# Sandwich layer on eight cores: weight planes behind a gate, the last head's norms and signs moved, block 14 closed by two other engines

## Chip, cores and metric

One Trainium2 chip, all 8 cores. Each core computes one of the 8 batch entries by itself, with the same program. The time is that of the slowest core, in microseconds (us) on the device. Engines: TensorE (PE), VectorE (DVE), ScalarE (ACT), GpSimd (POOL), SyncE (SP, which here only issues DMAs).

## The reference

A layer of two parts, each wrapped in plain layer norms, on x of 2048 rows by 2048 columns per batch entry (H = 16 heads of D = 128):

```python
proj = x @ w_qkv; q, k, v = split(proj)
q, k = apply_rope(q), apply_rope(k)
q, k = layernorm(q, scale, bias), layernorm(k, scale, bias)   # over D, per head
a = tril((q @ k.T) ** 4)
out = (a / sum(a, -1)) @ v  ->  out @ w_out                      # attention part
...
bw = where(w >= 0, 1, -1) * mean(abs(w), axis=1)                 # feed-forward part
ffn = x @ bw.T + bias
...
x = x + _layernorm(attn(_layernorm(x)))
x = x + _layernorm(ffn(_layernorm(x)))
```

## The kernel before

**Stage A**, up to about 1050 us. After x has been normalised and transposed into LNXT, the heads are worked through by one list, `steps()` (L108), which every engine walks in the same order, doing its own part of each item. In round p of 1 to 17 the list interleaves, over 16 steps `m` of four quarters `q` each: the projection of head p (`qkv`), statistics and norms of head p-1 (`stats`, `norm`), and the causal attention of head p-2 (`s`: scores of a block of 512 queries and 128 keys; `pv`: product with the values; `epi`: division by the row sum, L666 and L673; `spill`: transposing the head's output and storing it to `attn_sc`). What is left of a round behind its last score block runs over into the next (`left`).

ACT squares each score block out of PSUM (L812), and squares it again (L817); the list of `squared_by_vector` (L76) gives some second squares of head 14 and three of four of head 15 to DVE (L660). POOL multiplies diagonal blocks with a triangle (L869). A `norm` item is two DVE instructions (L642) that write QN. For heads up to 14, `final` then has SyncE transpose QN into QFM and KFM by DMA (L932), and `gain` scales them on DVE (L654). Head 15 (round 16) has no projection beside it; there PE transposes QN itself in four `turn` items (L474), which DVE evicts and scales (L648), each before its place in the list is passed.

The feed-forward weight's rows come in 16 planes (`fwload`, L875), one per head. Four `fwsign` items turn a plane into signs (L684), absolute values (L687) and add these to ACC (L691) on DVE; `fwstore` stores the signs to `sgn_sc`. Two `alpha` items sum ACC over the partitions by float32 matmuls (L484; they wait for all 64 additions, `ala`), and DVE scales the result (L696). The output projection's weight comes in 16 planes (`wout`, L887) into LNXT, which the projection of head 15 has read by then. Every engine runs its part in order: an item that waits holds up all behind it on that engine.

**Stage B**, from about 1050 us, works on 16 blocks of 128 rows in the order of `row_steps()`: projection of block c with wout (`proj`, L501), then fp8 matmuls of block c-2 against the signs (`ffn`, L515), four PSUM banks of 512 columns each. It starts its loads (L891 to L899) and LN2C's writing when all of stage A has landed (`stage_a_over`, L348). DVE's order is `row_parts()` (L376). Per bank DVE multiplies with alpha (L740), adds the bias that now lies in ACC (L743) and takes statistics (L747). `factors` (L754 to L760) makes the norm's scale cm[3] and a shift cm[7]; ACT adds the shift to x in place (L836), and `close` is DVE's x = y * scale + x (L766), after which the block is stored (L911 by POOL, L974 by SyncE for the last block in four pieces). For the last two blocks the order is written out by hand: block 14's `close` stands ahead of block 15's fourth bank.

Of the kernel before, what the change touches and what calls it, by code (L numbers as in the profile page):

```python
# [11 lines left out]
AOT = mybir.AluOpType  # L12
# [5 lines left out]
H = 16  # L18
D = 128
MC = 16  # L20
# [87 lines left out]
def steps():  # L108

    left = []
    for p in range(1, H + 2):
        ua = list(attention_steps(p - 2)) if p >= 2 else []
        last = [k for k, (_, what) in enumerate(ua) if what[0] == "s"]
        if ua and p <= H:
            after = [what for _, what in ua[last[-1] + 1:]]
            ua = ua[:last[-1] + 1]
        else:
            after = []  # L120
        total = sum(weight for weight, _ in ua)
        done, ia, normed = 0.0, 0, 0
        if 1 <= p <= H:
            yield ("stats", p - 1, 0, 0)
        for m in range(MC):
            if 1 <= p <= H:
                while normed < min(MC, (m + 1) * (16 / 13 if p < H else 4)):
                    yield ("norm", p - 1, normed, 0)
                    normed += 1
                if m == 12 and p < H:  # L130
                    yield ("final", p - 1, 0, 0)
                if m == 15 and p < H:
                    yield ("gain", p - 1, 0, 0)
                if 2 <= m < 6 and p == H:
                    yield ("turn", p - 1, (m - 2) // 2, m % 2)
            for q in range(4):
                if p < H:
                    yield ("qkv", p, m, q)
                for _ in range(3 if m == 0 else 0):
                    if left:  # L140
                        yield left.pop(0)
                while ia < len(ua) and done <= total * (4 * m + q + 1) / 64:
                    done += ua[ia][0]
                    yield ua[ia][1]
                    ia += 1
            if m == 1 and 1 <= p and p + 1 < H:
                yield ("wload", p + 1, 0, 0)
            if m == 2 and p == 1:
                yield ("fwload", 0, 0, 0)
            if 8 <= m < 12 and 1 <= p <= H:  # L150
                yield ("fwsign", p - 1, m - 8, 0)
            if m == 4 and 1 <= p < H:
                yield ("fwload", p, 0, 0)
            if p == H - 1 and 1 <= m <= 11:
                yield ("wout", m - 1, 0, 0)
            if p == H + 1 and m in (4, 9):
                yield ("alpha", m // 5, 0, 0)
            if m == 14 and 1 <= p <= H:
                yield ("fwstore", p - 1, 0, 0)
        while ia < len(ua):  # L160
            yield ua[ia][1]
            ia += 1
        left = after
        if p == H - 1:
            for m in range(11, MC):
                yield ("wout", m, 0, 0)


def build_nc():
# [17 lines left out]
    with contextlib.ExitStack() as top:  # L187
# [122 lines left out]
        consts, ones = sem("consts"), sem("ones")  # L310
        xst, xag, xsd, xrc, xnm = sem("xst"), sem("xag"), sem("xsd"), sem("xrc"), sem("xnm")
        lnc, xtr, xev = sem("lnc"), sem("xtr"), sem("xev")
        qrg = sem("qrg")
        pq, t1s, t2s, vp, qr = sem("pq"), sem("t1s"), sem("t2s"), sem("vp"), sem("qr")
        qst, hst, hsd, qn, qf = sem("qst"), sem("hst"), sem("hsd"), sem("qn"), sem("qf")
        tq = sem("tq")
# [59 lines left out]
        def row_parts():  # L376

            for kind, c in row_steps():
                if kind == "proj":
                    yield ("proj", c, 0)  # L380
                elif c < MC - 2:
                    for nb in range(4):
                        yield ("bank", c, nb)
                    yield ("factors", c, 0)
                    yield ("close", c, 0)
            a, b = MC - 2, MC - 1
            for nb in range(4):
                yield ("bank", a, nb)
            yield ("bank", b, 0)
            yield ("factors", a, 0)  # L390
            yield ("bank", b, 1)
            yield ("bank", b, 2)
            yield ("close", a, 0)
            yield ("bank", b, 3)
            yield ("factors", b, 0)
            yield ("close", b, 0)
# [372 lines left out]
        def scalar_program(s):  # L769
# [50 lines left out]
            for kind, c in row_steps():  # L820
                if kind == "proj":
                    bm, om = BM[c % 5], OM[c % 2]
                    w.wait_ge(bag, c + 1)
                    s.activation(bm[:, 2:3], bm[:, 1:2], ACTF.Sqrt,
                                 bias=cp(C_EPS)).then_inc(bsd, 1)
                    w.wait_ge(oag, c + 1)
                    s.activation(om[:, 2:3], om[:, 1:2], ACTF.Sqrt,
                                 bias=cp(C_EPS)).then_inc(osd, 1)
                else:
                    cm, x = CM[c % 2], X[c % 5]  # L830
                    w.wait_ge(yag, c + 1)
                    s.activation(cm[:, 2:3], cm[:, 1:2], ACTF.Sqrt,  # L832
                                 bias=cp(C_EPS)).then_inc(csd, 1)
                    w.wait_ge(cst, 3 * c + 3)
                    for n, cols in pieces(c):
                        s.activation(x[:, cols], x[:, cols], ACTF.Identity,  # L836
                                     bias=cm[:, 7:8]).then_inc(xsh, 1)

        def gpsimd_program(g):
# [22 lines left out]
            for kind, h, a, b in steps():  # L862
# [8 lines left out]
                elif kind == "fwload":  # L871
                    kc = h
                    w.wait_ge(lnc, 16)
                    w.wait_ge(ala, 4 * (kc - 1))
                    g.dma_start(out=wc_plane(kc),  # L875
                                in_=fwt[kc * 128:(kc + 1) * 128, :]
                                ).then_inc(d_fw[kc % 2], 16)
                elif kind == "fwstore":
                    kc = h
                    w.wait_ge(sg, 4 * (kc + 1))  # L880
                    g.dma_start(out=sgn_h[kc * 128:(kc + 1) * 128, :],
                                in_=sg_plane(kc)).then_inc(d_fs[kc % 2], 16)
                elif kind == "wout":
                    w.wait_ge(pq, 240 + h + 1)
                    if h >= 11:
                        w.wait_ge(d_qk[1], 240)
                    g.dma_start(out=LNXT[:, h * E:(h + 1) * E],  # L887
                                in_=wout[h * 128:(h + 1) * 128, :]).then_inc(d_wo, 16)
# [11 lines left out]
            for kind, c in row_steps():  # L900
                if kind == "proj":
                    if c + 3 < MC:
# [3 lines left out]
                                                             [[H * 128, 128], [1, H * 128]])  # L906
                                    ).then_inc(d_ar[n % 3], 16)
                else:
                    if c < MC - 1:
                        w.wait_ge(fin, c + 1)  # L910
                        g.dma_start(out=out_h[c * 128:(c + 1) * 128, :], in_=X[c % 5][:]  # L911
                                    ).then_inc(d_out[c % 5], 16)
                    if c + 5 < MC:
# [6 lines left out]
        def sync_program(y):  # L920
# [49 lines left out]
                ).then_inc(d_l2[c % 3], 16)  # L970
            c = MC - 1
            for n, cols in pieces(c):
                w.wait_ge(fin, n + 1)
                y.dma_start(out=out_h[c * 128:(c + 1) * 128, cols], in_=X[c % 5][:, cols]  # L974
                            ).then_inc(d_last, 16)
            w.wait_ge(d_last, 64)
# [50 lines left out]
```

## Time and profile before

| | |
|---|---|
| median of 3 timed runs | 1512.87 us (1512.81 to 1514.31) |
| the profiled execution | 1508.59 us |
| its span, slowest core (core 7) | 1507.1 us; cores 1502.9 to 1507.1 |
| busy, core 7 | PE 1408.6, DVE 1166.1, ACT 787.7, POOL 194.6 us |

The page of the slowest core cuts the span into 40 slices of 37.7 us; a digit is the busy share in tenths (9: 90% or more), PEclk the granted clock of TensorE.

```profile
PE   2898999999999999999999999767999999999996
...
DVE  4968888887888888888888878755577777777777
ACT  3951777777777767777777777676000101001001
...
PEclk9999999999999999999999999879999999999998
DMA  9752352443533624615524447946833343342222
```

The dip in slices 26 to 28 is the handover from stage A to stage B.

### The profile page before, as it was taken

How to read it: one execution, taken by the hardware profiler on the slowest of the kernel's cores; microseconds unless marked ns; L12 is line 12 of the kernel's file. 1: busy time of each engine (PE TensorE's matmuls, PEld its weight loads, DVE VectorE, ACT ScalarE, POOL GpSimd, SP SyncE). 2: the span in 40 equal slices, each digit the busy share in tenths (PEclk: the TensorE clock that was granted, in tenths of full speed). 3: DMA queues.
4: the chain of work that ended last, by engine and by line, in shares of the span. 5: the costliest groups of instructions: out<-in, count | busy, mean ns of one | idle time of the engine just before them, and what ended most of it. 6: DMA issues, size and time to landing. Idle time of an engine off the chain costs nothing.

```text
span 1507.1 us, 31652 instructions; the slowest of 8 cores (1502.9 to 1507.1 us)
## 1 busy us (share of the span) xinstructions
PE 1408.6 (93%) x9256; PEld 809.4 (54%) x9256; DVE 1166.1 (77%) x3180; ACT 787.7 (52%) x1642; POOL 194.6 (13%) x390
## 2 busy tenths in 40 slices
PE   2898999999999999999999999767999999999996
PEld 1555666666666666666666666444444444444442
DVE  4968888887888888888888878755577777777777
ACT  3951777777777767777777777676000101001001
POOL 1110121110211111211111103211100000000000
PEclk9999999999999999999999999879999999999998
DMA  9752352443533624615524447946833343342222
GB/s 252 267 92 55 58 98 58 85 77 72 92 61 69 112 51 71 115 41 85 98 59 85 77 68 123 145 76 156 275 109 98 112 132 93 114 137 85 98 57 84
DMA packets 181734, 154.14 MB, mean 102 GB/s; under 512 B 164384, under 2 KB 164384, under 8 KB 173376
## 3 DMA queue, kind: packets, MB, share of 16 engines
q0 software_dynamic: 15840, 89.73, 26.0%
q1 hardware_dynamic: 165728, 62.40, 19.2%
q8 instruction: 80, 1.31, 0.3%
q14 instruction: 86, 0.70, 0.2%
HBM read 132.19 MB, written 29.36 MB: 107 GB/s over the span
## 4 chain that ended last, share of the span: by engine, by line
PE 57%; DVE 25%; issue 8%; DMA 5%; ACT 2%; SPq 1%; DVEq 1%; POOL 0%; ACTq 0%; POOLq 0%
PE P L408 23%; PE P L501 13%; PE P L515 12%; PE P L460 4%; PE P L443 4%; DVE QN L642 3%; DVE T L550 2%; DVE T L547 2%; DVE QST L574 2%; DVE QR L561 2%; DMA AFM<-xb 2%; DMA KFM<-QN 2%; DVE OUTH L673 2%; DVE XST L593 2%; DMA L2F<-LN2C 1%
## 5 line engine op out<-in xcount | busy, mean ns | idle before, releaser
L408 PE MATMUL P<-WH,LNXT 128*128 128x384 bf16 x4096 | 757.9, 326 | 23.9 <-ACT VPAD L776 11.1
L408 PEld LDWEIGHTS P<-WH,LNXT 128*128 128x128 bf16 x4096 | 394.4, 98 | 287.1 <-issue 40.9
L812 ACT ACTIVATE XB<-P 128x512 bf16<-128x512 f32 (+3 forms) x640 | 329.8, 521 | 13.8 <-PE P L443 11.7
L817 ACT ACTIVATE S4B<-XB 128x512 bf16<-128x512 bf16 (+3 forms) x379 | 219.5, 579 | 54.6 <-ACT XB L812 1.3
L443 PE MATMUL P<-QFM,KFM 128*128 128x512 bf16 (+3 forms) x640 | 224.7, 356 | 8.0 <-DVE KFM L654 3.8
L515 PE MATMUL P<-SW,L2F 128*128 128x512 fp8e4 x1024 | 223.3, 379 | 1.2 <-DMA L2F<-LN2C 1.2
L501 PE MATMUL P<-LNXT,WH 128*128 128x512 bf16 x1024 | 223.3, 379 | 0.1
L869 POOL TENSOR_TENSOR S4B<-S4B,TRI 128x128 bf16<-128x128 bf16 x160 | 76.9, 482 | 703.9 <-ACT S4B L817 701.2
L515 PEld LDWEIGHTS P<-SW,L2F 128*128 128x128 bf16 x1024 | 100.2, 98 | 122.2 <-issue 1.7
L501 PEld LDWEIGHTS P<-LNXT,WH 128*128 128x128 bf16 x1024 | 100.0, 98 | 120.9 <-issue 0.2
L547 DVE TENSOR_TENSOR T<-P,CS 128x256 f32<-128x256 f32 x256 | 106.5, 416 | 62.7 <-PE P L408 62.4
L642 DVE TENSOR_SCALAR QN<-QR,MEANS,RQ 128x128 bf16<-128x128 f32 x512 | 148.2, 341 | 1.7
L574 DVE BATCH_NORM_STATS2 QST<-QR 128x6 f32<-128x128 f32 x512 | 124.6, 285 | 25.9 <-POOL QR L857 0.5
L817 ACT ACTIVATE LNC<-XB 128x512 bf16<-128x512 bf16 (+3 forms) x219 | 119.6, 546 | 30.7 <-ACT XB L812 1.3
L561 DVE TENSOR_TENSOR QR<-T 128x256 f32<-128x256 f32 x240 | 105.9, 441 | 25.4 <-DVE T L550 0.7
L776 ACT ACTIVATE VPAD<-P 128x128 bf16<-128x128 f32 x176 | 48.8, 278 | 120.6 <-DVE T L550 120.6
L550 DVE TENSOR_TENSOR T<-P,CS 128x256 f32<-128x256 f32 x256 | 106.0, 414 | 0.0
L460 PE MATMUL P<-VPAD,S4B 128*128 128x129 bf16 x968 | 94.1, 221 | 7.4 <-DVE OUTH L673 4.8
L832 ACT ACTIVATE CM<-CM,CP 128x1 f32<-128x1 f32 x16 | 4.7, 295 | 175.1 <-DVE CM L750 175.1
L460 PEld LDWEIGHTS P<-VPAD,S4B 128*128 128x128 bf16 x968 | 72.3, 98 | 37.7 <-issue 11.6
L673 DVE TENSOR_SCALAR OUTH<-P,RINV 128x128 bf16<-128x128 f32 x256 | 78.2, 347 | 14.7 <-DVE RINV L666 2.5
L443 PEld LDWEIGHTS P<-QFM,KFM 128*128 128x128 bf16 x640 | 63.5, 100 | 29.3 <-issue 13.5
(101 smaller groups left out, 1103.0 us busy)
## 6 DMA issues: line engine op xcount, KB each, us to landing
WH<-wqkv POOLq DMA_DIRECT2D x16, 1536.0 KB, 14.8
X<-xb POOLq DMA_DIRECT2D x9, 1024.0 KB, 5.4
out<-X POOLq DMA_DIRECT2D x9, 1024.0 KB, 4.5
XB<-fwt POOLq DMA_DIRECT2D x16, 512.0 KB, 8.4
LNXT<-wout POOLq DMA_DIRECT2D x16, 512.0 KB, 13.3
attn_sc<-AFM SPq DMA_DIRECT2D x15, 512.0 KB, 17.1
XB<-xb SPq DMA_DIRECT2D x7, 1024.0 KB, 7.3
WH<-attn_sc POOLq DMA_DIRECT2D x13, 512.0 KB, 6.0
```

Of the source, the lines that this page charges most:

```text
L408: mm = t.matmul(PQ[m % 2][:, 0:384], LNXT[:, m * E + kc * 128:m * E + (kc + 1) * 128], WH[par][:, kc * 384:(kc + 1) * 384], start=(kc == 0 ...
L443: t.matmul(PS[u % 4][:, 0:512 - s0], KFM[par][:, j * 128:(j + 1) * 128], QFM[par][:, i * 512 + s0:(i + 1) * 512], start=True, stop=True).t ...
L460: mm = t.matmul(PV[:, 256 * sub:256 * sub + 129], S4B[u % 8][:, 128 * sub - s0:128 * sub - s0 + 128], vpad(h, j * 129, 129), start=(j == 0 ...
L501: mm = t.matmul(bank[:, nb * 512:(nb + 1) * 512], AT[c % 3][:, kc * 128:(kc + 1) * 128], LNXT[:, kc * N + nb * 512:kc * N + (nb + 1) * 512 ...
L515: mm = t.matmul(PC[:, nb * 512:(nb + 1) * 512], L2F[c % 3][:, kc * 128:(kc + 1) * 128], SW[:, kc * E + nb * 512:kc * E + (nb + 1) * 512], ...
L547: v.tensor_tensor(T1[b][:], PQ[b][:, 0:256], AP(CS, m * 128, [[2 * MC * 128, 128], [0, 2], [1, 128]]), AOT.mult).then_inc(t1s, 1)
L550: v.tensor_tensor(T2[b][:], AP(P1, b * 512 + 64, [[2048, 128], [128, 2], [-64, 2], [1, 64]]), AP(CS, (MC + m) * 128, [[2 * MC * 128, 128], ...
L561: v.tensor_tensor(QR[:, m * 256:(m + 1) * 256], T1[b][:], T2[b][:], AOT.add).then_inc(qr, 1)
L574: v.bn_stats(QST[:, col * 6:col * 6 + 6], QR[:, o:o + 128]).then_inc(qst, 1)
L642: v.tensor_scalar(QN[:, k * N + m * 128:k * N + m * 128 + 128], QR[:, o:o + 128], MEANS[:, col:col + 1], RQ[:, col:col + 1], AOT.subtract, ...
L812: s.activation(S2B[u % 4][:, 0:nj], PS[u % 4][:, 0:nj], ACTF.Square).then_inc(s2, 1)
L817: s.activation(S4B[u % 8][:, 0:nj], S2B[u % 4][:, 0:nj], ACTF.Square).then_inc(s4, 1)
```

## The change

- `wout` planes 8, 9 and 10 are no longer issued during round 15 but after it, with planes 11 to 15, behind the wait for head 14's transposes (`d_qk`).
- In round 16 the `norm` items of head 15 no longer come four at a time ahead of steps 0 to 3, but one behind each quarter of these steps. The `turn` items stay at steps 2 to 5.
- The four `fwsign` items of plane 15 go from steps 8 to 11 of round 16 to steps 2, 5, 8 and 11 of round 17 (attention of head 15), its `fwstore` from step 14 of round 16 to step 12 of round 17, and the `alpha` items from steps 4 and 9 of round 17 to steps 12 and 14. In the list, fwsign 3 then stands behind score block (3,6), the first `alpha` behind (3,8), the second behind (3,12).
- Block 14's `close` leaves DVE. ACT writes y * scale + shift into Y (one instruction of 2048 columns, as before on X), POOL adds Y to X in two halves of 1024 columns and then stores the block. The counts of `fin` are lowered by one.

```diff
-                while normed < min(MC, (m + 1) * (16 / 13 if p < H else 4)):
+                while p < H and normed < min(MC, (m + 1) * 16 / 13):
...
+                if p == H and m < 4:
+                    yield ("norm", p - 1, 4 * m + q, 0)
...
-            if 8 <= m < 12 and 1 <= p <= H:
+            if 8 <= m < 12 and 1 <= p < H:
                 yield ("fwsign", p - 1, m - 8, 0)
+            if p == H + 1 and m in (2, 5, 8, 11):
+                yield ("fwsign", H - 1, m // 3, 0)
...
-            if p == H - 1 and 1 <= m <= 11:
+            if p == H - 1 and 1 <= m <= 8:
                 yield ("wout", m - 1, 0, 0)
-            if p == H + 1 and m in (4, 9):
-                yield ("alpha", m // 5, 0, 0)
-            if m == 14 and 1 <= p <= H:
+            if p == H + 1 and m in (12, 14):
+                yield ("alpha", m // 2 - 6, 0, 0)
+            if m == 14 and 1 <= p < H:
                 yield ("fwstore", p - 1, 0, 0)
+            if m == 12 and p == H + 1:
+                yield ("fwstore", H - 1, 0, 0)
...
-            for m in range(11, MC):
+            for m in range(8, MC):
                 yield ("wout", m, 0, 0)
...
             yield ("bank", b, 2)
-            yield ("close", a, 0)
             yield ("bank", b, 3)
...
+                    if c == MC - 2:
+                        s.activation(Y[c % 2][:], Y[c % 2][:], ACTF.Identity,
+                                     bias=cm[:, 7:8], scale=cm[:, 3:4]).then_inc(xsh, 1)
+                        continue
...
-                    if h >= 11:
+                    if h >= 8:
                         w.wait_ge(d_qk[1], 240)
...
+                    if c == MC - 2:
+                        w.wait_ge(xsh, c + 1)
+                        w.wait_ge(o1, c + 1)
+                        for half in range(2):
+                            cols = slice(half * 1024, (half + 1) * 1024)
+                            g.tensor_tensor(X[c % 5][:, cols], X[c % 5][:, cols],
+                                            Y[c % 2][:, cols], AOT.add).then_inc(shut, 1)
+                        w.wait_ge(shut, 2)
                     if c < MC - 1:
-                        w.wait_ge(fin, c + 1)
+                        w.wait_ge(fin, min(c + 1, MC - 2))
                         g.dma_start(out=out_h[c * 128:(c + 1) * 128, :], in_=X[c % 5][:]
```

## Rows read from the trace of the kernel before

**Rows 1.** PE in order of time, core 7: start, length (us), engine, line, instruction, shapes, count
```profile
1464.73 29.09 PE L515 MATMUL P<-SW,L2F 128*128 128x512 fp8e4 x134
```

**Rows 2.** DVE in order of time at the end; in brackets: idle before, released by
```profile
1492.38 0.69 DVE L743 TENSOR_TENSOR Y<-Y,ACC 128x512 f32<-128x512 f32 x1
...
1493.79 2.33 DVE L766 SCALAR_TENSOR_TENSOR X<-Y,CM,X 128x2048 f32<-128x2048 f32 x1
...
1496.04 0.68 DVE L740 TENSOR_TENSOR Y<-P,CS 128x512 f32<-128x512 f32 x1
```

**Rows 3.** ACT in order of time, heads 14 and 15
```profile
1009.59 0.60 ACT L812 ACTIVATE XB<-P 128x512 bf16<-128x512 f32 x1 [2.02 <-PE P L443]
...
1012.17 0.60 ACT L812 ACTIVATE XB<-P 128x512 bf16<-128x512 f32 x1 [0.70 <-PE P L443]
...
1030.11 1.58 ACT L812 ACTIVATE XB<-P 128x512 bf16<-128x512 f32 x3 [1.15 <-PE P L443]
...
1044.29 2.04 ACT L812 ACTIVATE XB<-P 128x512 bf16<-128x512 f32 x4
```

**Rows 4.** PE in order of time, heads 14 and 15, and the first fp8 product
```profile
986.72 1.01 PE L474 MATMUL P<-IDENT,QN 128*128 128x128 bf16 x8 [2.08 <-DVE KFM L648]
...
1008.20 0.81 PE L460 MATMUL P<-LNC,S4B 128*128 128x129 bf16 x6 [2.46 <-DVE OUTH L673]
...
1026.22 0.27 PE L460 MATMUL P<-VPAD,S4B 128*128 128x129 bf16 x2 [0.96 <-DVE OUTH L673]
...
1027.46 1.88 PE L484 MATMUL P<-ACC,ONE 128*128 128x512 f32 x4
...
1093.07 7.28 PE L515 MATMUL P<-SW,L2F 128*128 128x512 fp8e4 x33 [1.24 <-DMA L2F<-LN2C]
```

**Rows 5.** SyncE's DMA issues in order of time
```profile
897.43 1.36 SPq L932 DMA_TRANSPOSE QFM<-QN  x1
...
956.63 5.47 SPq L932 DMA_TRANSPOSE QFM<-QN  x1
```

**Rows 6.** DVE in order of time, scaling of heads 13 and 14
```profile
905.47 0.81 DVE L654 TENSOR_SCALAR KFM<-KFM,GAM,BET 128x2048 bf16<-128x2048 bf16 x1 [0.58 <-DMA KFM<-QN]
...
965.70 0.81 DVE L654 TENSOR_SCALAR QFM<-QFM,GAM,BET 128x2048 bf16<-128x2048 bf16 x1 [2.33 <-DMA QFM<-QN]
...
968.16 0.81 DVE L654 TENSOR_SCALAR KFM<-KFM,GAM,BET 128x2048 bf16<-128x2048 bf16 x1 [1.64 <-DMA KFM<-QN]
```

**Rows 7.** spans of the cores
```profile
core 5: 1503.8 us, clock 0.984
```

**Rows 8.** DVE in order of time, head 15's norms
```profile
975.38 0.16 DVE L666 RECIPROCAL RINV<-P 128x2 f32<-128x2 f32 x1
...
976.97 4.19 DVE L642 TENSOR_SCALAR QN<-QR,MEANS,RQ 128x128 bf16<-128x128 f32 x16
...
981.07 1.34 DVE L648 TENSOR_SCALAR QFM<-P,GAM,BET 128x1024 bf16<-128x1024 f32 x1
```

**Rows 9.** DVE in order of time, heads 14 and 15
```profile
1000.02 0.42 DVE L684 TENSOR_SCALAR XB<-XB 128x512 fp8e4<-128x512 bf16 x1
...
1001.66 0.22 DVE L660 TENSOR_TENSOR LNC<-XB 128x128 bf16<-128x128 bf16 x1
...
1041.89 1.37 DVE L660 TENSOR_TENSOR LNC<-XB 128x512 bf16<-128x512 bf16 x3
```

**Rows 10.** windows: us, busy PE, PEld, DVE, ACT, POOL; granted clock; DMA share; GB/s
```profile
1008.00:1012.00 4.00, 3.80 (x27) 3.01 (x28) 2.39 (x7) 1.74 (x3) 0.00 (x0) 0.50 0.02 6
```

**Rows 11.** ACT in order of time at the end
```profile
1489.55 2.00 ACT L836 ACTIVATE X<-X,CM 128x2048 f32<-128x2048 f32 x1 [2.68 <-DVE CM L760]
```

**Rows 12.** groups by form: count | busy us, mean ns | idle before
```profile
L857 POOL TENSOR_TENSOR QR<-T 128x256 f32<-128x256 f32 x16 | 11.7, 728 | 75.0 <-DVE T L550 75.0
```

**Rows 13.** POOL in order of time, head 14's last triangles
```profile
1016.86 0.82 POOL L869 TENSOR_TENSOR LNC<-LNC,TRI 128x128 bf16<-128x128 bf16 x2
```

**Rows 14.** DVE in order of time, beside them
```profile
1017.12 0.65 DVE L660 TENSOR_TENSOR LNC<-XB 128x128 bf16<-128x128 bf16 x1 [0.64 <-ACT XB L812]
```

More of the change, by code:

```diff
@@ L312, in build_nc @@
         lnc, xtr, xev = sem("lnc"), sem("xtr"), sem("xev")
-        qrg = sem("qrg")
+        qrg, shut = sem("qrg"), sem("shut")
         pq, t1s, t2s, vp, qr = sem("pq"), sem("t1s"), sem("t2s"), sem("vp"), sem("qr")
@@ L972, in sync_program @@
             for n, cols in pieces(c):
-                w.wait_ge(fin, n + 1)
+                w.wait_ge(fin, n)
                 y.dma_start(out=out_h[c * 128:(c + 1) * 128, cols], in_=X[c % 5][:, cols]
```

## The prediction

> **What bounds the kernel now.** I read the profile from the end backwards. The matmul rows of the last stretch show how the second half works: TensorE (PE) runs 29.09 us without a gap and stops at 1493.82 [rows 1]. In the row blocks PE is the bound, and an edit there pays only at the two ends. Behind the last matmul VectorE (DVE) works alone, and the rows of its tail are the path to the end: it closes block 14 at 1493.79 for 2.33 us, and reaches block 15's last bank only at 1496.04 [rows 2]. Then I read the handover between head 15's projection and the attention of heads 14 and 15, 956 to 1050 us, engine by engine. No engine is full there. ScalarE (ACT) has most work of the last two attention stages, and its waits name PE's score matmuls [rows 3]; those stand in PE's order behind products that wait for DVE's normalised outputs [rows 4]. So in that stretch a DVE instruction costs its full time where it stands ahead of an epilogue (L666, L673) for which PE waits, and nothing where DVE has a gap. The same instruction has two prices, by its place.
>
> All shifts below are on core 7, the slowest: profiled execution 1508.59 us, span 1507.1. The median of the timed runs is 1512.87; I add the sum to it.
>
> **The weight planes (wout).** Before, planes 8 to 10 are under way when SyncE issues head 14's two transposes at 956.63 [rows 5]. KFM is in at 968.16, 11.5 us later; for head 13, with no planes about, it was 8.0 us, 897.43 to 905.47 [rows 5, 6]. Planes 8 to 10 now go behind the gate, so I take 8.0 us: 964.6. DVE was free at 963.4 (965.70 less its wait of 2.33), scales QFM (0.8), then KFM to 965.4, where before it ended at 968.98 [rows 6]. Gain 3.6 us, the whole of it on the path: rope, row stats and norms of head 15 stand behind it. Bound: 2 us (transposes no faster than half way) to 4. What is moved: eight issues on GpSimd (POOL) in a row, some 4.3 us, ahead of head 14's first triangle products; the first of these comes late, but its product waits for epilogues of head 13 anyway. Nothing but the wait on all planes needs planes 8 to 15, and it comes 80 us later. Cost nothing.
>
> Core 7's first fp8 product waited 1.24 us for its transposed rows [rows 4], which queue behind the loads started at the end of the attention. Below, the last attention stage grows behind its second spill, so these loads start earlier relative to the projection. I count that wait as gone: together 4.8 us. But the result is the slowest core, and core 5 stands at 1503.8 [rows 7], 3.3 us ahead; other cores have less of both waits. Between 3.3 and 4.8 I take **-4.1**.
>
> **Norms by quarter steps.** The 32 norm instructions, 4 transpose evictions and epilogues of head 14's stage are the same; only the order changes. One block (two instructions) is 0.52 us (4.19 for 8 blocks), an epilogue pair 0.79 (two pairs from 975.38 to 976.97), an eviction 1.26 (its 1.34 less what the next one overlaps) [rows 8]. Before, norms run ahead: when the third group of transposes (turn) is asked for, norm 15 is long done and PE waits only for KFM's eviction, 986.72 [rows 4]. Now, from the same start 973.03 (four blocks ahead of 975.38; 8 norms and two epilogues 5.8, then a turn that PE makes while DVE idles 1.3, eviction 1.26, epilogue 0.8, four norms 2.1, eviction 1.26, epilogue 0.8, four norms 2.1) norm 15 ends at 988.5, and that turn follows directly. It starts 2.0 us later, and behind it in PE's order stand score blocks that ACT is short of. The early epilogues gain 0.3 at the start, which ACT loses again here. **+2.0**, bounds 0 and +2.5.
>
> **Signs out of head 14's stage.** One fwsign takes DVE 1.60 us (1000.02 to the next item at 1001.66 [rows 9]); four make 6.4 us. Most of that lies in DVE's slack, until the epilogue of row group 2: PE waits 2.46 us for it at 1008.20 [rows 4], and ACT 2.02 and 0.70 us behind PE [rows 3]. PE's clock there is 0.50 [rows 10], the 1.2 GHz level, after it had idled. With the signs gone the epilogue is done 3 us sooner. Gain the two waits, 2.7, and a little for products at the higher clock: **-3.0**, bounds -2 and -4.5. What is late next is ACT itself.
>
> **Signs and alphas in head 15's stage.** DVE squares three of four score blocks here and has less slack. fwsign 0 lies ahead of epilogue (0,1), for which PE already waits 0.96 us at 1026.22 [rows 4]: +1.6. The first alpha is gone from there, and with it ACT's wait of 1.15 at 1030.11 [rows 3]. fwsign 1 again stands ahead of an epilogue: the running sum is then +1.9. fwsign 2 falls mostly into a DVE gap, and the second alpha is gone (PE 1.7 us): +1.8. fwsign 3 follows the square of block (3,6), 1042.8 on the clock of before (two of three squares from 1041.89 [rows 9]), so ends at 1044.4. The new first alpha stands on PE behind score block (3,8) and waits for all signs. So PE stands idle, then does four float32 matmuls, 1.7 us until the next product can start (1.88 busy at 1027.46 [rows 4]), then two products and score block (3,9), 0.9: ACT gets it at 1047.0 instead of 1044.29 [rows 3], +2.7. The second alpha, four blocks later, again holds PE for 1.7 us when ACT has 0.9 less than that in hand: +0.9. DVE's last squares recover 0.3. Sum **+5.1**, bounds +2 (DVE ahead of my schedule, the wait hidden) and +7. The store of the signs, moved past several items of POOL's queue, lands before the last spill does. Cost nothing.
>
> **Block 14 closed by ACT and GpSimd.** ACT's instruction stays one of 2.00 us, from 1489.55 [rows 11], on Y instead of X. DVE loses its 2.33 us; PE's bank is ready at 1493.82 [rows 1], so with nothing else DVE starts at about 1494.0 instead of 1496.04: -2.0, one end of this term. But GpSimd now reads and writes SBUF for two adds of 1024 columns. Nearest row: 0.728 us for 256 columns of float32 (L857 [rows 12]); four times that is 2.9, and 2.6 if part of it is fixed (two 128-column products in 0.82 us [rows 13]). Two adds: 5.5 us, from 1491.7 to 1497.2. What do they do to DVE? A square of 128 columns takes 0.22 us [rows 9]; the one at 1017.12, beginning under two GpSimd products that follow each other without a gap, 1016.86 to 1017.68, took 0.65 and ended 0.09 behind them [rows 13, 14]. It has two inputs in SBUF, as has the add of ACC (L743) at 1492.38 [rows 2]. By that row this add stands still until 1497.1, 4.7 us. From its start to the next bank's multiply were 1.41 us (1492.38 to 1493.79), so the multiply comes at 1498.5 instead of 1496.04: **+2.4**, bounds -2.0 and +2.8.
>
> A page of the Trainium skill speaks against this edit: SBUF — State Buffer, section Who interferes with whom, says that a VectorE instruction with two SBUF inputs and a GpSimd instruction that reads SBUF exclude each other, each for its whole length. The trace agrees (0.65 us against 0.22). Read for one GpSimd instruction at a time it gives the third rival below.
>
> **Sum.** -4.1 + 2.0 - 3.0 + 5.1 + 2.4 = +2.4 us: 1515.3 us. About 3 us (0.2%) is what a measurement of this kernel can tell from no change, so this is "same".
>
> **Rivals.**
> First, **PE's clock falls in the new wait** (slower). PE would stand about 2.5 us waiting for the last signs; at 1008, after 2.46 us of waiting, its clock was at half [rows 4, 10]. Then both alphas and the products between them take twice their time: 2 x 1.7 = 3.4 us more, 1518.7. It decides from the point where the wait for the signs lasts as long as the one at 1008; for it speaks that stretch, against it that ACT's own work covers part of the wait if the signs end sooner. Chance 0.2.
> Second, **the adds on GpSimd don't hold DVE** (two float32 operands are another case than the bf16 squares, or the long instruction gives way): the tail gains its 2.0, the sum is -2.0 and the time 1510.9. Against it stands the row at 1017.12. Chance 0.15.
> Third, **DVE gets in between the two adds**. The first add ends at 1494.4, ACC's add runs to 1494.9, the second GpSimd add to 1497.7; the next bank's own add would want to start at 1496.5 and waits to 1497.6. The tail costs +0.8 instead of +2.4: 1513.7. Chance 0.15, the row at 1017.12 shows DVE passed over between two products. This is how the Trainium skill's rule would go.
> Fourth, **the sign wait is hidden and the turns don't slip**: DVE runs ahead of my schedule, +2 for head 15's stage and 0 for the norms, so -2.7 with the tail as forecast, -7 with the tail free; taken at 1509.5. For it: all my shifts there are built by hand from one core's rows, and DVE has over 10 us of idle time in that stage. Chance 0.15. That the planes' gate does nothing is in the bounds of the first term.
>
> **How the numbers follow.** Forecast as summed 0.35, rivals 0.2, 0.15, 0.15, 0.15. The forecast's own range is 1512.3 to 1518 (the terms' bounds, half of them at a time); it holds "same" 0.22 and "slower" 0.13. Faster: the fourth and a third of the second, 0.2. Slower: the first and 0.13 of the forecast, and little else, 0.35. Same: the rest, 0.45. From 1508.5 to 1520 no more than 2 in 10 is left out.
>
> **What would show it.** Gate: KFM's scaling (L654) ends 3 us sooner against the transposes' issue, and its wait is below 1 us. Norms: the third group of transposes on PE starts some 13.7 us behind the first norm before, 15.7 after. Signs: no wait above 1 us before the first product of row group 3 in head 14's stage. Alpha: PE stands over 2 us ahead of the first L484, and ACT waits over 2 us behind it. Tail: the add L743 of bank 2 of block 15 lasts or waits 4 us and more, ending with the second GpSimd add; if it takes 0.7, the second rival holds. I am wrong above all if PE's in-order queue reaches the alpha after the signs are done, or if the port is not held by float32 adds.

## The result, and the profile after

The changed kernel's median is 1517.27 us beside 1513.74 us for the kernel before on the same chip: ratio 1.0029, 95% interval 1.0021 to 1.0038, so 4.4 us slower (3.2 to 5.8). The ratio leaves out executions that a lower granted clock on one die had slowed, two of twelve on each side; the medians hold them. The forecast was 1515.3 us, +2.4, called "same". The time lies in the range, and the sign of the sum was right; its size was not. By the forecast's own bar of about 3 us, 4.4 is "slower", to which it gave 0.35.

| | before | after |
|---|---|---|
| profiled execution, us | 1508.59 | 1517.38 |
| its span (slowest core) | 1507.1 (core 7) | 1515.9 (core 4) |
| shortest span | 1502.9 (core 3) | 1511.2 (core 3) |

The profiled execution before lies 5 us under that kernel's median, so these spans differ by 8.8 us where the times differ by 4.4.

First the handover, on core 7, as in [rows 5, 6, 4]. SyncE and DVE in order of time:

```profile
957.50 1.84 SPq L949 DMA_TRANSPOSE QFM<-QN  x1
959.40 3.65 SPq L949 DMA_TRANSPOSE KFM<-QN  x1
...
965.18 0.82 DVE L659 TENSOR_SCALAR KFM<-KFM,GAM,BET 128x2048 bf16<-128x2048 bf16 x1 [0.22 <-DMA KFM<-QN]
```

From the transposes' issue to KFM scaled are 8.5 us (957.50 to 966.00) where it was 12.3 (956.63 to 968.98). On PE the third turn and then the last row stage, core 7:

```profile
986.83 1.01 PE L479 MATMUL P<-IDENT,QN 128*128 128x128 bf16 x8 [5.19 <-DVE QN L647]
...
1006.46 0.81 PE L465 MATMUL P<-LNC,S4B 128*128 128x129 bf16 x6 [0.82 <-DVE OUTH L678]
...
1025.74 0.27 PE L465 MATMUL P<-VPAD,S4B 128*128 128x129 bf16 x2 [2.62 <-DVE OUTH L678]
1033.09 0.27 PE L465 MATMUL P<-VPAD,S4B 128*128 128x129 bf16 x2 [2.30 <-DVE OUTH L678]
...
1044.98 3.75 PE L489 MATMUL P<-ACC,ONE 128*128 128x512 f32 x4 [1.88 <-DVE ACC L696]
1051.76 1.88 PE L489 MATMUL P<-ACC,ONE 128*128 128x512 f32 x4
```

The third turn stands 5.2 us for the norms; the wait of 2.46 us in head 14's stage [rows 4] is down to 0.82; and in head 15's stage there are three waits of 1.9 to 2.6 us where before none was over 1.2: before the products behind the epilogues of row groups 0 and 1, and before the first alpha, whose four products then last 3.75 us where the second alpha's last 1.88. ACT, on core 4, is short of scores behind that alpha for 5.4 us:

```profile
1050.77 0.60 ACT L817 ACTIVATE XB<-P 128x512 bf16<-128x512 f32 x1 [5.42 <-PE P L448]
```

Windows of core 4 (columns as in [rows 10]; the third from the last is the granted clock):

```profile
1008.00:1012.00 4.00, 2.80 (x25) 1.56 (x24) 1.10 (x3) 3.71 (x8) 0.00 (x0) 1.00 0.00 0
...
1016.00:1020.00 4.00, 2.20 (x11) 0.93 (x10) 1.60 (x7) 2.97 (x7) 1.35 (x4) 0.50 0.00 2
1020.00:1024.00 4.00, 3.01 (x15) 1.40 (x13) 2.58 (x9) 3.39 (x7) 0.61 (x2) 0.50 0.70 131
1024.00:1028.00 4.00, 2.16 (x16) 1.84 (x18) 1.97 (x7) 1.23 (x4) 1.38 (x4) 0.50 0.80 168
...
1044.00:1048.00 4.00, 2.43 (x3) 1.17 (x4) 1.48 (x4) 1.20 (x2) 0.61 (x1) 0.58 0.98 284
```

In the window of [rows 10] the clock is full on this core, where it was 0.73 before (on core 7 it is 0.79, where it was 0.50). It is at the 1.2 GHz level from 1016 to 1028, and low again, 0.58, in the first alpha. The first of these dips is not new: before, core 4 had 0.62 and 0.52 from 1016 to 1024.

The end, core 4, GpSimd and DVE in order of time:

```profile
1500.14 5.09 POOL L923 TENSOR_TENSOR X<-X,Y 128x1024 f32<-128x1024 f32 x2 [13.81 <-ACT Y L841]
1505.79 0.57 POOL L928 DMA_DIRECT2D out<-X  x1 [0.56 <-POOL X L923]
...
1500.66 2.36 DVE L748 TENSOR_TENSOR Y<-Y,ACC 128x512 f32<-128x512 f32 x1
...
1504.52 1.26 DVE L748 TENSOR_TENSOR Y<-Y,ACC 128x512 f32<-128x512 f32 x1
```

The bias add of block 15's bank 2 (banks are counted from 0) lasts 2.36 us and gets in between GpSimd's two adds; bank 3's runs into the second one and lasts 1.26. All eight cores show the same pair of durations.

### The profile page after: what moved, and what is told of

Its sections match the earlier page's. It is cut to its first block, busy times and chain, and to the rows that moved or that the text cites. A ratio compares the mean times of both kernels' runs of the same rounds, so it can differ in the third digit from the quotient of the medians.

```text
span 1515.9 us, 31519 instructions; the slowest of 8 cores (1511.2 to 1515.9 us)
## 1 busy us (share of the span) xinstructions
PE 1405.3 (93%) x9121; PEld 812.4 (54%) x9256; DVE 1166.4 (77%) x3179; ACT 789.0 (52%) x1642; POOL 199.9 (13%) x392
## 4 chain that ended last, share of the span: by engine, by line
PE 57%; DVE 25%; issue 8%; DMA 5%; ACT 2%; SPq 1%; DVEq 1%; POOL 0%; ACTq 0%; POOLq 0%
PE P L413 22%; PE P L506 15%; PE P L520 12%; PE P L465 4%; DVE QN L647 4%; PE P L448 3%; DMA KFM<-QN 3%; DVE QST L579 3%; DVE T L552 2%; DVE T L555 2%; DVE QR L566 2%; DMA AFM<-xb 2%; DVE OUTH L678 2%; DVE XST L598 2%; DVE XB L689 1%
## 5 line engine op out<-in xcount | busy, mean ns | idle before, releaser
L413 PEld LDWEIGHTS P<-WH,LNXT 128*128 128x128 bf16 x4096 | 394.5, 98 | 287.5 <-issue 41.5
L448 PE MATMUL P<-QFM,KFM 128*128 128x512 bf16 (+3 forms) x535 | 185.2, 352 | 4.9 <-ACT XB L817 4.3
```

Of the source, the lines that this page charges most:

```text
L413: mm = t.matmul(PQ[m % 2][:, 0:384], LNXT[:, m * E + kc * 128:m * E + (kc + 1) * 128], WH[par][:, kc * 384:(kc + 1) * 384], start=(kc == 0 ...
L448: t.matmul(PS[u % 4][:, 0:512 - s0], KFM[par][:, j * 128:(j + 1) * 128], QFM[par][:, i * 512 + s0:(i + 1) * 512], start=True, stop=True).t ...
```

## The experiments

Each ratio is against the kernel before on the same chip. Beside the time I read five stretches of every trace, each as the mean of the eight cores: K, from the issue of head 14's transposes to KFM scaled; 14, from ACT's first score block of head 14 to the first of head 15; 15, from there to the projection's first product; P, from there to the first fp8 product; and End, from the last product to the span's end.

| kernel | ratio | 95% interval | K | 14 | 15 | P | End |
|---|---|---|---|---|---|---|---|
| before | 1 | | 10.4 | 45.9 | 32.9 | 42.1 | 13.0 |
| the change | 1.0029 | 1.0021 to 1.0038 | 8.7 | 46.3 | 41.4 | 42.1 | 13.9 |
| e1_gate | 0.9975 | 0.9965 to 0.9984 | 8.7 | 46.4 | 32.3 | 42.9 | 13.0 |
| e2_norms | 1.0014 | 1.0003 to 1.0024 | 11.8 | 48.5 | 33.1 | 42.4 | 13.1 |
| e3_signs | 1.0032 | 1.0019 to 1.0045 | 11.9 | 43.1 | 40.7 | 42.2 | 13.1 |
| e4_tail | 1.0005 | 0.9994 to 1.0016 | 11.0 | 45.9 | 33.2 | 41.7 | 13.9 |
| e5_slots | 0.9991 | 0.9982 to 1.0000 | 10.9 | 44.3 | 33.0 | 42.0 | 13.0 |
| e6_late_adds | 1.0013 | 1.0004 to 1.0022 | 10.3 | 45.9 | 33.0 | 41.7 | 15.5 |
| e7_signs_sooner | 1.0024 | 0.9995 to 1.0054 | 10.6 | 43.2 | 40.1 | 41.5 | 13.0 |
| e8_combo | 0.9999 | 0.9986 to 1.0011 | 8.7 | 43.9 | 32.7 | 42.6 | 15.6 |
| e10_alphas_late | 0.9994 | 0.9981 to 1.0006 | 11.7 | 46.0 | 32.8 | 41.8 | 13.0 |
| e11_signs_behind | 0.9981 | 0.9969 to 0.9994 | 10.7 | 43.0 | 33.7 | 42.7 | 13.1 |
| e12_gate_slots | 0.9978 | 0.9963 to 0.9994 | 8.6 | 44.1 | 33.0 | 42.5 | 13.1 |

K without the gate is 10.3 to 12.0 from profile to profile, so a difference of one microsecond there is nothing; with the gate it is 8.6 or 8.7 in all four profiles. Each row of stretches is one execution, the ratio is of many, so the stretches need not add up to it.

**The four parts, each alone.** First the gate:

```diff
-            if p == H - 1 and 1 <= m <= 11:
+            if p == H - 1 and 1 <= m <= 8:
...
-                    if h >= 11:
+                    if h >= 8:
```

> The kernel before with the first part of the change alone: weight planes 8 to 10 behind the wait for head 14's transposes. Theory: the two transposes take 8.0 us from issue to KFM in place instead of 11.5 on core 7, nothing else changes: 3.3 to 4.8 us faster at the slowest core (ratio 0.997 to 0.998). Rival: the saved time is lost again, since eight planes together hold the DMA queues later and the spill of head 13 and the loads behind it come late: within 1 us of before.

Measured: 0.9975, -3.8 us, with K 8.7. Then the norms by quarter steps alone:

```diff
-                while normed < min(MC, (m + 1) * (16 / 13 if p < H else 4)):
+                while p < H and normed < min(MC, (m + 1) * 16 / 13):
...
+                if p == H and m < 4:
+                    yield ("norm", p - 1, 4 * m + q, 0)
```

> The kernel before with head 15's norms by quarter steps alone. Theory: the third group of transposes on PE starts 16 us behind the first norm instead of 13.7, with PE waiting about 5 us for the last norm; 2 to 3 us slower. Rival: the early epilogues of head 13 win more at the head of the stage than the late turn loses: 0 to 1 us faster.

Measured: 1.0014, +2.1 us; head 14's stage is 2.6 us longer. Then signs, their store and the alphas:

```diff
-            if 8 <= m < 12 and 1 <= p <= H:
+            if 8 <= m < 12 and 1 <= p < H:
...
+            if p == H + 1 and m in (2, 5, 8, 11):
+                yield ("fwsign", H - 1, m // 3, 0)
...
-            if p == H + 1 and m in (4, 9):
-                yield ("alpha", m // 5, 0, 0)
+            if p == H + 1 and m in (12, 14):
+                yield ("alpha", m // 2 - 6, 0, 0)
```

> The kernel before with only the last signs, their store and the alphas moved. Theory: 3 us won in head 14's stage (no wait over 1 us before the first product of query group 3), 6 to 8 us lost in head 15's, most of it where PE stands idle for the last signs and then does the float32 matmuls at the lower clock: 3 to 5 us slower. Rival: the full change's loss there comes from its other parts (the state in which the stage is entered), then this alone is within 1 us of before.

Measured: 1.0032, +4.8 us: 2.8 gained in head 14's stage, 7.8 lost in head 15's. And block 14 ended by ACT and GpSimd:

```diff
-            yield ("close", a, 0)
...
+                            g.tensor_tensor(X[c % 5][:, cols], X[c % 5][:, cols],
+                                            Y[c % 2][:, cols], AOT.add).then_inc(shut, 1)
```

> The kernel before with block 14 closed by ScalarE and GpSimd alone. Theory (the two adds of bias wait for one GpSimd add each, 1.7 and 0.6 us, and that eats the 2.3 us of the removed instruction): within 0.5 us of before. Rival (the adds of the bias are hidden, the removed instruction counts): 2 us faster. Rival as in the prediction's sum: 2.4 us slower.

Measured: 1.0005, +0.8 us, not told from none; the end is 0.9 us longer on the mean of the cores. The four add up to -3.8 + 2.1 + 4.8 + 0.8 = +3.9 us against +4.4 measured for all. Nothing shows that the parts hide or feed one another, but with each of them known to 1.4 to 2 us either way, an effect of 2 us between them would not be seen.

**What the signs cost, and why.** The rest of the runs asks which of signs, alphas and places bears the 7.8 us. First, where it arises. ACT's score blocks of head 15 serve as milestones: how much later than before each begins, counted from the stage's first block, mean of the eight cores. Block (3,8) is the last ahead of the first late alpha, (3,9) the one behind it.

| kernel | (2,0) | (3,8) | (3,9) | projection's first product |
|---|---|---|---|---|
| the change | +2.2 | +2.5 | +7.7 | +8.5 |
| e3_signs | +2.2 | +2.6 | +7.1 | +7.8 |
| e7_signs_sooner | +2.1 | +4.3 | +6.6 | +7.2 |
| e10_alphas_late | -0.1 | -1.9 | -0.7 | -0.1 |
| e11_signs_behind | +0.3 | -1.5 | +0.2 | +0.8 |

In e3, 4.5 of the 7.8 us arise at the first alpha. The alpha itself accounts for 1.2 of them by e10, where it stands at the same place and waits for nothing; most of the rest is its wait for the last signs, 2.1 us, and its products at the lower clock, 2.91 us for the four instead of 1.88. PE stands idle 5.0 us longer in this stage than before and is busy 2.8 us longer with the same products.

e7 takes the last two signs one and two steps sooner, so that the alpha need not wait for them:

```diff
-            if p == H + 1 and m in (2, 5, 8, 11):
-                yield ("fwsign", H - 1, m // 3, 0)
+            if p == H + 1 and m in (2, 5, 7, 9):
+                yield ("fwsign", H - 1, (2, 5, 7, 9).index(m), 0)
```

> As e3_signs, but the four sign items stand at steps 2, 5, 7 and 9 of head 15's stage instead of 2, 5, 8 and 11; the alphas stay at 12 and 14. Theory (the wait of the first alpha for the last signs, and the lower clock that follows it, make most of the loss): TensorE does not wait for the signs, the float32 matmuls take 1.9 us busy instead of 3.75, and 3 us of e3_signs' loss are gone: ratio 0.999 to 1.002. Rival (the alphas' late place itself costs): ratio as e3_signs, 1.003.

Measured: 1.0024 (0.9995 to 1.0054, too wide to tell the two apart); the stage is 40.1, 0.6 us less than in e3, and the first alpha's products still last 3.00 us on the mean of the cores (2.91 in e3, 2.15 before). The alpha no longer waits on any core. But the wait is not gone, it has moved: the last sign now stands ahead of the epilogue of row group 2, and PE waits for that instead (core 1):

```profile
1041.97 0.27 PE L464 MATMUL P<-VPAD,S4B 128*128 128x129 bf16 x2 [1.65 <-DVE OUTH L677]
...
1044.46 2.99 PE L488 MATMUL P<-ACC,ONE 128*128 128x512 f32 x4
```

PE's waits for OUTH and for the signs are 8.8 us together in e7 and 9.1 in e3. So e7 shows that the low clock does not need the alpha's own wait; it does not show that a wait for the last signs is cheap. e10 moves the alphas and leaves the signs:

```diff
-            if p == H + 1 and m in (4, 9):
-                yield ("alpha", m // 5, 0, 0)
+            if p == H + 1 and m in (12, 14):
+                yield ("alpha", m // 2 - 6, 0, 0)
```

> Only the two alphas are moved, from steps 4 and 9 of the last round to steps 12 and 14; the signs stay in head 14's stage, as before. It parts the 7.8 us that the last row stage grew by in the run with signs and alphas moved. First theory, the signs carry it (9 instructions of VectorE ahead of the epilogues and the lower clock behind them): the stage from head 15's first score square to the first projection product is 33 to 35 us here (32.9 before), and the ratio to before is 1.000 to 1.0012. Rival, the alphas bear it as much, since their eight products of up to 3.75 us each at the low clock now lie among the last scores, where nothing is left to do beside them: the stage is 36.5 to 38 us and the ratio 1.002 to 1.003.

Measured: 0.9994, the stage 32.8. The alphas are as cheap late as early while the signs are done; the 7.8 us come with the signs. (The 3.75 us in the expectation are for four products together, not for each.) e11 keeps all of e3, the number of DVE instructions too, but puts sign items 0, 1 and 3 of plane 15 (the expectation calls them planes) directly behind an epilogue pair:

```diff
                     yield ua[ia][1]
+                    if p == H + 1 and ua[ia][1][0] == "epi" and ua[ia][1][3] == 1 and ua[ia][1][2] < 3:
+                        yield ("fwsign", H - 1, (0, 1, 3)[ua[ia][1][2]], 0)
...
-            if p == H + 1 and m in (2, 5, 8, 11):
-                yield ("fwsign", H - 1, m // 3, 0)
+            if p == H + 1 and m in (8,):
+                yield ("fwsign", H - 1, 2, 0)
```

> The signs and alphas moved as in the change, but the signs of planes 0, 1 and 3 stand directly behind both epilogues of query groups 0, 1 and 2 instead of ahead of one of them (plane 2's at step 8 as in the change), so that no product of TensorE that frees a buffer waits for an epilogue that is queued behind 2.4 us of signs. First theory, the cost comes of those waits (2.6 and 2.2 us in the changed kernel): the last row stage is 36.5 to 38.5 us (40.7 with the signs where the change puts them, 32.9 before), and the ratio to before is 1.0005 to 1.002. Rival, it is VectorE's extra 9.6 us and the low clock wherever the signs stand: the stage stays at 39.5 to 41 us and the ratio at 1.0025 to 1.0035.

Measured: 0.9981, the stage 33.7. Of the 7.8 us seven are gone, more than either theory gave. Item 3 is also done sooner this way, so that the first alpha waits only 0.87 us, and its four products last 1.95. DVE in order of time, first in e3 (core 4), a sign ahead of the second half of the epilogue:

```profile
1023.32 0.42 DVE L688 TENSOR_SCALAR XB<-XB 128x512 fp8e4<-128x512 bf16 x1
1023.85 0.29 DVE L691 TENSOR_SCALAR XB<-XB 128x512 uint16<-128x512 uint16 x1
1024.31 0.85 DVE L695 TENSOR_TENSOR ACC<-XB,ACC 128x512 f32<-128x512 bf16 x1 [0.17 <-DVE XB L691]
1025.09 0.15 DVE L670 RECIPROCAL RINV<-P 128x2 f32<-128x2 f32 x1
1025.36 0.61 DVE L677 TENSOR_SCALAR OUTH<-P,RINV 128x128 bf16<-128x128 f32 x2
1025.88 0.68 DVE L664 TENSOR_TENSOR S4B<-XB 128x384 bf16<-128x384 bf16 x3
1029.28 0.43 DVE L664 TENSOR_TENSOR LNC<-XB 128x512 bf16<-128x512 bf16 x1 [2.72 <-PE P L464]
```

and in e11 (core 4), behind it:

```profile
1024.91 0.61 DVE L679 TENSOR_SCALAR OUTH<-P,RINV 128x128 bf16<-128x128 f32 x2
1025.43 0.42 DVE L690 TENSOR_SCALAR XB<-XB 128x512 fp8e4<-128x512 bf16 x1
1025.96 0.33 DVE L693 TENSOR_SCALAR XB<-XB 128x512 uint16<-128x512 uint16 x1
1026.46 0.69 DVE L697 TENSOR_TENSOR ACC<-XB,ACC 128x512 f32<-128x512 bf16 x1 [0.17 <-DVE XB L693]
1027.07 0.69 DVE L666 TENSOR_TENSOR S4B<-XB 128x384 bf16<-128x384 bf16 x3
1028.61 0.48 DVE L666 TENSOR_TENSOR LNC<-XB 128x512 bf16<-128x512 bf16 x1 [0.86 <-PE P L466]
```

In e3 the 1.8 us of the sign item return as a wait of PE for OUTH, and after it DVE itself waits 2.72 us for the products that PE now makes late: each engine waits in turn for the other. In e11 DVE goes straight on. PE's waits on core 4 of e3:

```profile
1026.11 0.27 PE L464 MATMUL P<-VPAD,S4B 128*128 128x129 bf16 x2 [2.72 <-DVE OUTH L677]
1033.96 0.38 PE L464 MATMUL P<-VPAD,S4B 128*128 128x129 bf16 x2 [2.42 <-DVE OUTH L677]
...
1046.24 2.98 PE L488 MATMUL P<-ACC,ONE 128*128 128x512 f32 x4 [2.56 <-DVE ACC L695]
```

In e11 the core has one wait over 1.2 us in this stretch, 1.23 at 1049.98, and the clock stays up once it has risen:

```profile
1028.00:1032.00 4.00, 2.88 (x21) 1.57 (x22) 3.07 (x11) 3.29 (x7) 0.81 (x3) 1.00 0.45 80
```

where e3 has 0.76 (and 0.67 in the next four microseconds, against 1.00):

```profile
1028.00:1032.00 4.00, 3.35 (x19) 1.75 (x17) 2.35 (x8) 3.27 (x6) 0.00 (x0) 0.76 0.23 46
```

**A cheaper way to relieve head 14's stage.** e5 leaves the signs in it, two steps sooner:

```diff
-            if 8 <= m < 12 and 1 <= p <= H:
+            if 8 <= m < 12 and 1 <= p < H:
...
+            if 6 <= m < 10 and p == H:
+                yield ("fwsign", p - 1, m - 6, 0)
```

> The kernel before with the last four sign items two steps earlier in head 14's stage (steps 6 to 9 instead of 8 to 11), store and alphas where they were. Theory (the signs cost where the epilogue of query group 2 waits behind them, not by their 6.4 us on VectorE): the waits of 2.46 us on TensorE and 2.02 on ScalarE go, nothing is paid in head 15's stage: 2 to 3 us faster. Rival (VectorE's gaps don't cover them there either): within 1 us of before.

Measured: 0.9991, the stage 1.6 us shorter. That is a bit over half of what moving them out gives, with nothing to pay in the next stage; the interval of the ratio reaches 1.0000.

**The end.** e6 is e4 in which each half of the addition waits for a bias add of DVE in block 15, the first half for bank 2's, the second for bank 3's:

```diff
                         for half in range(2):
+                            w.wait_ge(yb, 63 + half)
                             cols = slice(half * 1024, (half + 1) * 1024)
```

> Block 14 closed by ScalarE and GpSimd as in the change, but each of GpSimd's two adds waits until VectorE has done a bias add of block 15 (bank 2 for the first, bank 3 for the second). Theory (GpSimd's add and VectorE's two-input add exclude each other): bank 2's add takes 0.69 us again, bank 3's waits for the first GpSimd add some 0.8 us; about 1 us faster than before, if the late second add holds up neither the final adds of block 15 nor its store. Rival: the second add now excludes the final adds of block 15 (two inputs too): within 0.5 us of before or slower.

Measured: 1.0013, the end 2.5 us longer than before. DVE had what was meant for it: its last bank's multiply begins 0.11 us behind the last product (2.22 before, 1.64 in the change) and the bias adds of banks 2 and 3 are, core 5:

```profile
1494.59 0.69 DVE L742 TENSOR_TENSOR Y<-Y,ACC 128x512 f32<-128x512 f32 x1
...
1496.93 1.40 DVE L742 TENSOR_TENSOR Y<-Y,ACC 128x512 f32<-128x512 f32 x1
```

So DVE is not what sets the end. The instructions of the program's last line show what does. First the kernel before, core 7 (engine, instruction, count: shortest, median and longest in ns, start):

```profile
L187 POOLq DRAIN  x1: 5613/5613/5613, 1501.2 to 1501.2; - x1
...
L187 SPq DRAIN  x1: 7/7/7, 1505.9 to 1505.9; - x1
```

then the changed kernel, core 4, and e6, core 5:

```profile
L193 POOLq DRAIN  x1: 5613/5613/5613, 1510.0 to 1510.0; - x1
...
L193 SPq DRAIN  x1: 13/13/13, 1514.2 to 1514.2; - x1
```

```profile
L187 POOLq DRAIN  x1: 5613/5613/5613, 1505.7 to 1505.7; - x1
...
L187 SPq DRAIN  x1: 7/7/7, 1508.4 to 1508.4; - x1
```

GpSimd waits for its last store, block 14's, to land and then closes its queue for 5.61 us; the span ends 0.23 us behind that, on every core of these kernels. SyncE, whose stores carry block 15, is done sooner in all: by 0.3 to 0.9 us before (0.9 on core 7), by 2.1 to 3.3 us in e6. The end is block 14's, not block 15's, if by little before. e9 shows it from the other side. It puts two fills with zero, of 2,048 columns each (the expectation says 1,024), in place of the adds:

```diff
-                            g.tensor_tensor(X[c % 5][:, cols], X[c % 5][:, cols],
-                                            Y[c % 2][:, cols], AOT.add).then_inc(shut, 1)
+                            g.memset((X[c % 5], Y[c % 2])[half][:], 0.0).then_inc(shut, 1)
```

> The change of the tail alone, with GpSimd's two additions of block 14 replaced by two fills of 1,024 float32 columns each with zero: the waits and the places in the queues stay, but GpSimd only writes. Block 14's output is thus left wrong. In the run with the additions the bias additions of block 15's second and third bank lasted 2.36 and 1.26 us where 0.69 us is what they last with GpSimd idle. First theory, a large float32 operation of VectorE is held only by a GpSimd operation that also reads SBUF: both additions last 0.7 us, and the end from the last product is 13.0 to 13.3 us (13.9 with the additions, 13.0 before). Second theory, any operation of GpSimd in SBUF holds it: one of the additions lasts 1.2 us or more again, and the end stays at 13.5 us or more.

GpSimd and DVE in order of time, core 4:

```profile
1498.08 1.81 POOL L917 MEMSET X<- 128x2048 f32 x1 [13.78 <-ACT Y L835]
1499.82 1.80 POOL L917 MEMSET Y<- 128x2048 f32 x1
1502.19 0.53 POOL L921 DMA_DIRECT2D out<-X  x1 [0.56 <-POOL Y L917]
...
1498.64 0.69 DVE L742 TENSOR_TENSOR Y<-Y,ACC 128x512 f32<-128x512 f32 x1
...
1500.98 0.69 DVE L742 TENSOR_TENSOR Y<-Y,ACC 128x512 f32<-128x512 f32 x1
```

Beside fills DVE's adds last 0.69 us, as with GpSimd idle: the first theory holds: of the two kinds tried, only the one that reads holds them. The end is 12.3 us, shorter than either gave. With block 14's store issued this long behind the last product (mean of the cores), the end follows it at a fixed distance:

| kernel | store issued | last close ends | End | End less issue |
|---|---|---|---|---|
| e9_memset | 2.11 | 7.73 | 12.27 | 10.16 |
| before | 2.87 | 9.83 | 13.00 | 10.13 |
| the change | 3.68 | 9.80 | 13.90 | 10.22 |
| e6_late_adds | 5.34 | 8.46 | 15.54 | 10.20 |

DVE's last close goes back and forth between 7.7 and 9.8 with no effect. That another queue for this store would free the end was not tried.

**Put together.** e8 joins gate, signs at steps 6 to 9 and late adds:

```diff
-            if p == H - 1 and 1 <= m <= 11:
+            if p == H - 1 and 1 <= m <= 8:
...
+            if 6 <= m < 10 and p == H:
+                yield ("fwsign", p - 1, m - 6, 0)
...
+                            w.wait_ge(yb, 63 + half)
```

> Gate of e1_gate, signs of e5_slots, tail of e6_late_adds together, norms and alphas as before. If the parts add up: 3.8 + 2.5 + 1 = 7 us faster than before (ratio 0.995). If the gate's late planes or ScalarE take a part back: 4 to 5 us.

Measured: 0.9999; the end of 15.6 eats what the front gains. e12 is e8 without the change of the end:

```diff
-            if p == H - 1 and 1 <= m <= 11:
+            if p == H - 1 and 1 <= m <= 8:
...
+            if 6 <= m < 10 and p == H:
+                yield ("fwsign", p - 1, m - 6, 0)
```

> What gained by itself and nothing else: the late weight planes gated from plane 8 on, and the last head's signs two steps earlier within head 14's stage (steps 6 to 9); norms, alphas and the end as before. From the runs with one of the two alone, 0.9975 and 0.9991: if they add up, the ratio is 0.996 to 0.9972 (about 1,509 us). Rival, they draw on the same wait (the turns of head 15 begin sooner by either) and do not add: 0.9975 to 0.9985. The run with both and the late additions stood at 0.9999 with an end 2.6 us longer than before; without it 0.998 is what is left by that run.

Measured: 0.9978. It is 3.3 us faster than the kernel before (0.9 to 5.6), but its interval covers both "they add" (0.9966) and "they do not" (0.9975); this stays open. e11 with the gate was not run.

## Why the prediction was right or wrong

| term | forecast, us | alone, by the ratio | in its stretch |
|---|---|---|---|
| gate | -4.1 | -3.8 (-5.3 to -2.4) | K -1.7; core 7 -3.8 |
| norms | +2.0 | +2.1 (0.5 to 3.6) | stage 14 +2.6 |
| signs out of stage 14 | -3.0 | } +4.8 (2.9 to 6.8) | -2.8 |
| signs and alphas in stage 15 | +5.1 | } | +7.8 |
| tail | +2.4 | +0.8 (-0.9 to 2.4) | +0.9 |
| sum | +2.4 | +3.9 | +6.8 |
| the whole change | | +4.4 (3.2 to 5.8) | |

**Gate**: KFM is scaled 3.8 us sooner on core 7, 3.6 were forecast. The wait for L2F on core 7 is gone as said, 1.24 us, but nothing came of it: its projection runs 43.23 us instead of 41.60, since the clock is 0.68 at its start.

```profile
1056.00:1060.00 4.00, 3.31 (x12) 1.30 (x13) 1.47 (x6) 0.00 (x0) 0.94 (x3) 0.68 0.09 19
```

The mean gain of 1.7 us in K is too small, as the profile before had a short K: the nine profiles of the table without the gate average 11.0, so the gate takes 2.4 off. Over the executions behind e1's ratio the mean core is 2.7 us sooner than before, and the slowest 3.9; K also spreads less over the cores, 8.2 to 9.0 in e1 where it was 9.3 to 12.3. That the slowest core gains by this is likely and not shown; against e5, e12 shows 1.9 for the gate. "Cost nothing" for the eight issues on GpSimd stays open: e1's head 14 stage is 0.5 longer, where profiles of the same order differ by 0.1, but e8's and e12's are shorter than e5's.

**Norms**: right in mechanism and price. The third turn stands 16.8 us behind the first norm (970.06 to 986.83 on core 7; 16.1 in e2) where 15.7 were forecast and 13.7 was before.

**Signs out**: right, -2.8 for -3.0; what was left of the waits is 0.82 us on PE and none over 0.5 on ACT.

**Signs in**: this is the term that was mis-sized, and the largest: +7.8 (8.5 with all changes) instead of +5.1, above the bound of +7. By milestones the forecast had +1.8 at block (3,8), +4.5 at (3,9) and +5.1 at the end; the change shows +2.5, +7.7 and +8.5. So the step that failed is the first alpha's: 5.2 us between the two blocks where 2.7 were booked. The forecast took the four products at the price of the full clock, 1.7 us; they lasted 3.35 us on the mean of the cores, where at the full clock they last 1.88. That is 1.5 of the 2.5 us missed; the wait ahead of them, 2.1 us, was no longer than foreseen, and the rest is not traced. The second alpha and what follows, +0.6 forecast, cost 0.8. The early signs were mis-sized too, but less. The sentence that a DVE instruction costs its full time ahead of an epilogue was the right rule and a little too weak: against e10, where the alphas stand alike, sign items 0 and 1 put the scores back by 2.2 and 2.0 us for 1.8 us of DVE work each. Directly behind the epilogues, in e11, all four signs cost 0.9 us against e10.

The first rival (clock falls in the wait, 1518.7) is nearest in time, and its mechanism is most of what the forecast lacks: on core 4 the first alpha lasts 3.75 us. The second lasts 1.88, so the rival holds for one alpha of the two. It gave the wait for the signs as the cause; e7 has the low clock there without that wait, behind waits of 1.65 and 1.19 us for OUTH. The fourth rival fell: both its steps went the other way.

**Tail**: the sentence that DVE's rows are the path to the end was wrong. They were 0.9 us short of it before on core 7, 0.3 to 0.9 on the others, so no more than that was to be won there. The third rival's picture of DVE holds, on all cores: one add of 2.36 us, then 1.26, and no standstill of 4.7. For DVE that is a wash, 0.58 us sooner at the last bank and 0.55 later from there to the last close. Its +0.8 is close to the +0.9 measured, but by luck, as the +0.9 came by another way: the store of block 14 is issued 0.81 us later. The extrapolation from the square of 128 columns, held under two products in a row, to adds of 1,024 columns missed: between those DVE was let in. The second rival fell with the same rows.

On who holds whom, the Trainium skill's page SBUF — State Buffer, section Who interferes with whom, says that a VectorE instruction with two SBUF inputs contends with a GpSimd instruction that reads SBUF, and not with one that only writes it. The runs agree on both halves: 2.36 and 1.26 us beside the adds, 0.69 beside the fills.

## What to carry to other kernels

Where two engines hand buffers to each other in a fixed order, put independent work of one directly behind what the other waits for, not ahead of it: the last four signs cost 7.8 us as the change places them and 0.8 with three of them moved behind an epilogue. Before costing the end of a kernel, look at the last instruction of every queue, the closing ones included, and find which ended the span; a busy engine beside it proves nothing. And check a stretch's price by milestones, such as the start of each score block: they show which step cost it, where a run that removes one wait may only move it. Price products that follow a wait at both clock levels.

## What the runs showed of the hardware that I had not expected

GpSimd's closing instruction lasts 5.61 us on every core of the five kernels in which I read it, after its last store has landed, against 0.01 us for SyncE's and 0.91 for DVE's; so the issue of a store on GpSimd's queue stands 10.2 us ahead of the end here (10.0 to 10.7 by core), while SyncE, whose last issue ends at 1504.05 on core 7, closes at 1505.9. GpSimd's float32 add of 1,024 columns took 2.34 us when alone in its group (e6), less than the 2.75 estimated. Two such adds in a row let one DVE add in between them (5.09 us for the pair, 2 x 2.34 alone), where two bf16 products of 128 columns did not [rows 13, 14].
